# Linear attention in one fused block: scores on 32 rows per group of heads, sums with V as the weights, one mask in four on GpSimd

### What does this kernel compute?

```python
q = (jax.nn.elu(q) + 1.0) * scale            # 16 heads of 8 columns
k = jax.nn.elu(k) + 1.0
# in chunks of 32 rows, with S and Z carried from chunk to chunk:
attn = jnp.einsum('bhld,bhmd->bhlm', qi, ki) * causal
num = jnp.einsum('bhlm,bhme->bhle', attn, vi) + jnp.einsum('bhld,bhde->bhle', qi, S)
den = attn.sum(-1) + jnp.einsum('bhld,bhd->bhl', qi, Z)
S = S + jnp.einsum('bhmd,bhme->bhde', ki, vi)
Z = Z + ki.sum(axis=2)
...
out = num / jnp.maximum(den, 1e-06)[..., None]
return out @ W_out.T
```

### What was edited?

The scores of group g are now a matmul on the 32 rows that hold the group's heads, with K itself as weights; `kblk` and the mask `gm` are gone. A tile's four score matmuls stand together, in four banks. In the sums the operands change places: V, padded to 32 columns per head, is the weights, and the masked scores (128 columns) move; the four heads of a group write to four groups of 32 output partitions, so the result lies transposed. The state's share is four matmuls instead of one. ScalarE copies the transposed sums out of PSUM, four transposes per tile turn them back, and VectorE divides, now once per tile instead of once per sequence. Of a tile's four masks VectorE keeps three; for the fourth ScalarE copies the scores out and GpSimd multiplies by the mask. The order of work in all four loops is new, and the last layer-norm piece of a sequence moves one step later (`LA_TURN_LAG` is 3). The Q and K product now runs two sequences ahead. The diff, cut to its core:

```diff
+        VA, HW = LA_D + 1, 32
         neg = carve(BLK)
         ex = carve(BLK)
         qk = carve(2, BLK)
         qblk = carve(2, LA_PER_GROUP, LEN)
-        kblk = carve(2, LA_GROUPS, LEN)
-        va = carve(2, T, LA_HEADS * VA)
-        at = carve(4, LA_PER_GROUP, P)
+        va = carve(2, T, LA_HEADS * HW)
+        at_all = carve(T * LA_GROUPS * LA_PER_GROUP * P)
+        at = at_all.rearrange("p (t g j l) -> p t g j l", t=T, g=LA_GROUPS, j=LA_PER_GROUP)
...
+        NH = NB[:, :].rearrange("p (h c) -> p h c", c=HW)
...
             act.wait_ge(a_feat, i + 1)
-            act.wait_ge(a_nd, reached(G4 * (i - 1)))
+            act.wait_ge(a_nd, reached(T * (i - 1)))
             for j in range(LA_PER_GROUP):
                 ins = nc.scalar.activation(qblk[:, p, j, :], qk[:, p, 0:LEN], ACT.Copy, scale=hm[:, j:j + 1])
             ins.then_inc(a_qb, 1)
+
+        def la_scores_tensor(pe, i, p, t):
+
+            if t == 0:
+                pe.wait_ge(a_qb, i + 1)
+            pe.wait_ge(a_m, reached((G4 - 1) * (T * i + t)))
+            pe.wait_ge(a_me, reached(T * i + t))
             for g in range(LA_GROUPS):
-                nc.scalar.activation(kblk[:, p, g, :], qk[:, p, LEN:2 * LEN], ACT.Copy, scale=gm[:, g:g + 1])\
-                    .then_inc(a_kb, 1)
-
-        def la_scores_tensor(pe, i, p, g, t):
-
-            u = 2 * g + t
-            if u == 0:
-                pe.wait_ge(a_qb, i + 1)
-            if t == 0:
-                pe.wait_ge(a_kb, G4 * i + g + 1)
-            pe.wait_ge(a_m, reached(UNITS_A * i + u - 3))
-            nc.tensor.matmul(SC[u % 4][:, :], kblk[:, p, g, t * P:(t + 1) * P],
-                             qblk[:, p, :, t * P:(t + 1) * P], start=True, stop=True).then_inc(a_s, 1)
-
-        def la_mask_vector(dve, i, g, t):
-
-            u = 2 * g + t
-            tri4 = tri[:, :].rearrange("p (o l) -> p o l", o=1).to_broadcast([P, LA_PER_GROUP, P])
-            dve.wait_ge(a_s, UNITS_A * i + u + 1)
-            dve.wait_ge(a_nd, reached(G4 * i + g - 1))
-            nc.vector.tensor_tensor(at[:, u % 4, :, :], SC[u % 4][:, :].rearrange("p (j l) -> p j l", j=LA_PER_GROUP),
+                rows = slice(g * GROUP_ROWS, (g + 1) * GROUP_ROWS)
+                nc.tensor.matmul(SC[g][:, :], qk[rows, p, LEN + t * P:LEN + (t + 1) * P],
+                                 qblk[rows, p, :, t * P:(t + 1) * P], start=True, stop=True).then_inc(a_s, 1)
+
+        tri4 = tri[:, :].rearrange("p (o l) -> p o l", o=1).to_broadcast([P, LA_PER_GROUP, P])
+
+        def la_mask_vector(dve, i, t, g):
+
+            dve.wait_ge(a_s, G4 * (T * i + t) + g + 1)
+            dve.wait_ge(a_nd, reached(tiles_done(i - 1, t)))
+            nc.vector.tensor_tensor(at[:, t, g, :, :], SC[g][:, :].rearrange("p (j l) -> p j l", j=LA_PER_GROUP),
                                     tri4, ALU.mult).then_inc(a_m, 1)
 
+        def la_mask_scalar(act, i, t):
+
+            act.wait_ge(a_s, G4 * (T * i + t) + 1)
+            act.wait_ge(a_nd, reached(tiles_done(i - 1, t)))
+            nc.scalar.activation(at[:, t, 0, :, :], SC[0][:, :].rearrange("p (j l) -> p j l", j=LA_PER_GROUP), ACT.Copy)\
+                .then_inc(a_me, 1)
+
+        def la_mask_pool(pool, i, t):
+
+            wait_apart(pool, a_me, tiles_done(i, t), s_nhalf, 1)
+            nc.gpsimd.tensor_tensor(at[:, t, 0, :, :], at[:, t, 0, :, :], tri4, ALU.mult).then_inc(a_ma, 1)
...
-            nc.vector.tensor_tensor(state, STB, sm[:, :, :].rearrange("p h c -> p (h c)"), ALU.mult)\
-                .then_inc(a_state, 1)
-
-        def la_sums_tensor(pe, i, p, g):
-
-
-            if g == 0:
-                pe.wait_ge(a_o, reached(i))
-                pe.wait_ge(a_va, i + 1)
-            if g == 0:
-
-
+            dve.wait_ge(a_nd, reached(T * i))
+            nc.vector.tensor_tensor(state[:, :, 0:VA], STB, sm[:, :, :], ALU.mult).then_inc(a_state, 1)
+
+        def la_sums_tensor(pe, i, p, t):
+
+            pe.wait_ge(a_o, reached(T * i + t))
+            pe.wait_ge(a_va, i + 1)
+            if t == 1:
                 pe.wait_ge(a_state, i + 1)
-                nc.tensor.matmul(N[:, LA_HEADS * VA:2 * LA_HEADS * VA], qk[:, p, P:2 * P], state,
-                                 start=True, stop=False)
-            pe.wait_ge(a_m, UNITS_A * i + 2 * g + 2)
-            for t in range(T):
+                for g in range(LA_GROUPS):
+                    nc.tensor.matmul(NB[:, g * P:(g + 1) * P],
+                                     state[:, G4 * g:G4 * (g + 1), :].rearrange("p h c -> p (h c)"),
+                                     qk[:, p, P:2 * P], start=(g == 0), stop=False)
+            pe.wait_ge(a_m, (G4 - 1) * tiles_done(i, t))
+            pe.wait_ge(a_ma, tiles_done(i, t))
+            for g in range(LA_GROUPS):
                 for j in range(LA_PER_GROUP):
                     h = LA_PER_GROUP * g + j
-                    ins = nc.tensor.matmul(NH[:, t * LA_HEADS + h, :], at[:, (2 * g + t) % 4, j, :],
-                                           va[:, p, t, h * VA:(h + 1) * VA], start=False,
-                                           stop=(t == T - 1 and h == LA_HEADS - 1))
+                    ins = nc.tensor.matmul(NB[j * HW:(j + 1) * HW, g * P:(g + 1) * P], va[:, p, t, h * HW:(h + 1) * HW],
+                                           at[:, t, g, j, :], start=(t == 0 and g == 0), stop=(g == LA_GROUPS - 1))
             ins.then_inc(a_nd, 1)
 
-        def la_divide_vector(dve, i):
-            dve.wait_ge(a_nd, G4 * (i + 1))
+        def la_sums_scalar(act, i, t):
+            act.wait_ge(a_nd, tiles_done(i, t))
+            act.wait_ge(a_tn, reached(T * i + t))
+            nc.scalar.activation(nt, NB[:, :], ACT.Copy).then_inc(a_nt, 1)
+
+        def la_back_tensor(pe, i, t):
+            pe.wait_ge(a_nt, tiles_done(i, t))
+            for g in range(LA_GROUPS):
+                ins = nc.tensor.transpose(NB[:, g * P:(g + 1) * P], nt[:, g * P:(g + 1) * P], ident[:, :])
+            ins.then_inc(a_tn, 1)
+
+        def la_divide_vector(dve, i, t):
+            dve.wait_ge(a_tn, tiles_done(i, t))
             nc.vector.tensor_scalar(den, NH[:, :, LA_D], 1e-6, None, ALU.max).then_inc(a_den, 1)
-            dve.wait_ge(a_den, i + 1)
+            dve.wait_ge(a_den, tiles_done(i, t))
             nc.vector.reciprocal(rden, den).then_inc(a_rden, 1)
-            dve.wait_ge(a_rden, i + 1)
+            dve.wait_ge(a_rden, tiles_done(i, t))
             dve.wait_ge(a_ot, reached(i))
             nc.vector.tensor_tensor(
-                o.rearrange("p t (h c) -> p (t h) c", c=LA_D), NH[:, :, 0:LA_D],
-                rden.rearrange("p (h c) -> p h c", c=1).to_broadcast([P, T * LA_HEADS, LA_D]), ALU.mult)\
+                o[:, t, :].rearrange("p (h c) -> p h c", c=LA_D), NH[:, :, 0:LA_D],
+                rden.rearrange("p (h c) -> p h c", c=1).to_broadcast([P, LA_HEADS, LA_D]), ALU.mult)\
...
             def la_step(i, p):
+                la_mask_pool(pool, i, 0)
                 if not i_is(i, 0, 1):
-                    norm_pool(pool, 1, i - LA_LAG, 0)
+                    rstd_pool(pool, 1, i - LA_LAG, 0)
                 if i_is(i, 0):
                     pool.wait_ge(z_xnT, CHUNKS)
                 if not i_is(i, SEQS - 2, SEQS - 1):
                     pool_xT(pool, LA, i + 2, p)
+                if not i_is(i, 0, 1):
+                    residual_pool(pool, 1, i - LA_LAG)
+                la_mask_pool(pool, i, 1)
...
             def la_step(i, p):
                 more, live = not i_is(i, SEQS - 1, SEQS), not i_is(i, SEQS)
-                for g in range(LA_GROUPS):
-                    if g == 1 and not i_is(i, 0):
-                        la_divide_vector(dve, i - 1)
-                    if live:
-                        la_mask_vector(dve, i, g, 0)
-                    if g == 0 and live:
-                        la_state_vector(dve, i)
-                    if g == 1 and more:
-                        la_feat_vector(dve, i + 1, 1 - p, 0)
-                    if not i_is(i, 0, 1):
-                        run_piece(1, n1, g, i - LA_LAG, p)
-                    if live:
-                        la_mask_vector(dve, i, g, 1)
-                    if g == 2 and more:
-                        la_feat_vector(dve, i + 1, 1 - p, 1)
+                if not i_is(i, 0):
+                    la_state_vector(dve, i - 1)
+                    la_divide_vector(dve, i - 1, 0)
+                if not i_is(i, 0, 1, 2):
+                    run_piece(1, n1, 3, i - LA_TURN_LAG, 1 - p)
+                if live:
+                    for g in range(1, LA_GROUPS):
+                        la_mask_vector(dve, i, 0, g)
+                if not i_is(i, 0, 1):
+                    run_piece(1, n1, 0, i - LA_LAG, p)
+                if more:
+                    la_feat_vector(dve, i + 1, 1 - p, 0)
+                if not i_is(i, 0):
+                    la_divide_vector(dve, i - 1, 1)
+                if not i_is(i, 0, 1):
+                    run_piece(1, n1, 1, i - LA_LAG, p)
```

(171 more changed lines are left out.)

1 line of the change is left out of this document (removed).

### Where does the old version spend its time?

The page is one execution under the profiler, slowest core; times in us unless marked ns, Lnnn a source line. Parts: engine busy times, 40 slices in busy tenths (PEclk is TensorE's granted clock), DMA queues, the critical chain, the costliest instruction groups (busy, mean ns, idle before and its releaser), DMA issues.

```text
span 1386.3 us, 31477 instructions
## 1 busy us (share of the span) xinstructions
PE 1274.7 (92%) x10330; PEld 1053.6 (76%) x10330; DVE 998.4 (72%) x2481; ACT 774.6 (56%) x2324; POOL 522.6 (38%) x687
## 2 busy tenths in 40 slices
PE   3999999997898886899999999999999987899997
PEld 2777777766888886677777777777777765799997
DVE  5466666655788887668778877777787764788885
ACT  2233333312222221789889888888898886444442
POOL 3243333333444445445445444454454431111111
PEclk9999999986999998999999999999999998999999
DMA  8000000000000000000000000000000000000000
GB/s 267 1 1 1 0 0 0 0 1 1 2 1 0 0 0 1 2 2 2 2 1 2 1 0 0 0 0 0 0 0 0 1 1 1 1 12 11 11 11 17
DMA packets 14445, 12.30 MB, mean 9 GB/s; under 512 B 1922, under 2 KB 12708, under 8 KB 14116
## 3 DMA queue, kind: packets, MB, share of 16 engines
q1 hardware_dynamic: 14372, 11.35, 2.7%
HBM read 9.25 MB, written 2.10 MB: 8 GB/s over the span
## 4 chain that ended last, share of the span: by engine, by line
PE 59%; DVE 20%; issue 12%; POOL 4%; ACT 2%; DVEq 1%; POOLq 0%; ACTq 0%
PE bank L171 9%; PE bank L936 9%; PE bank L1030 8%; PE bank L528 8%; PE bank L477 7%; PE bank L1043 5%; PE bank L1001 4%; DVE work L1016 3%; PE bank L800 3%; DVE stat L278 2%; POOL rstd L345 2%; DVE work L1196 1%; DVE work L1188 1%; DVE yn L294 1%; PE bank L755 1%
## 5 line engine op out<-in xcount | busy, mean ns | idle before, releaser
L953 ACT ACTIVATE work<-bank,work 128x256 f32<-128x256 f32 x512 | 236.0, 473 | 67.1 <-DVE work L945 66.5
L945 DVE TENSOR_REDUCE work<-bank 128x2 f32<-128x512 f32 x256 | 164.2, 684 | 119.0 <-PE bank L936 119.0
L967 POOL TENSOR_TENSOR work<-work 128x512 f32<-128x512 f32 x64 | 66.5, 1040 | 291.6 <-DVE work L961 291.6
L919 POOL TENSOR_TENSOR work<-work 128x512 f32<-128x512 f32 x128 | 164.0, 1282 | 30.4 <-DVE work L911 20.6
L343 POOL TENSOR_SCALAR ve<-mv 128x2 f32<-128x2 f32 x128 | 28.5, 223 | 368.8 <-DVE mv L283 368.8
L973 ACT ACTIVATE work<-work 128x256 f32<-128x256 f32 x384 | 161.7, 510 | 0.0
L486 DVE TENSOR_TENSOR la_work<-bank,tri 128x512 f32<-128x512 f32 x128 | 87.8, 686 | 83.4 <-PE bank L477 83.3
L1001 PE MATMUL bank<-ident,work 128*128 128x128 f32 x1024 | 141.5, 280 | 5.3 <-POOL work L967 1.4
L1001 PEld LDWEIGHTS bank<-ident,work 128*128 128x128 f32 x1024 | 112.8, 142 | 37.4 <-issue 24.8
L800 PE MATMUL bank<-WrT,moe_work 128*128 128x128 f32 x1024 | 137.7, 278 | 0.7 <-POOL moe_work L777 0.7
L1030 PE MATMUL bank<-work 128*64 128x256 f32 x1024 | 127.4, 390 | 8.1 <-DVE work L1016 8.1
(11 more groups left out here) (170 smaller groups left out, 2922.7 us busy)
## 6 DMA issues: line engine op xcount, KB each, us to landing
X<-in_x SPq DMA_DIRECT2D x4, 512.0 KB, 6.1
wF<-in_L_ffn_h_w SPq DMA_DIRECT2D x2, 1024.0 KB, 9.8
out<-X SPq DMA_DIRECT2D x16, 128.0 KB, 1.8
w_qkv<-in_L_attn_w_qkv SPq DMA_DIRECT2D x1, 1536.0 KB, 9.1
WrT<-in_L_ffn_Wr SPq DMA_DIRECT2D x1, 1024.0 KB, 4.9
w_out<-in_L_attn_w_out SPq DMA_DIRECT2D x1, 512.0 KB, 10.4
wF<-in_L_ffn_w_w SPq DMA_DIRECT2D x2, 256.0 KB, 8.7
rope_sin<-in_rope_sin SPq DMA_DIRECT2D x1, 256.0 KB, 3.0
```

The costliest lines, as they stand in the source:

```text
L919: nc.gpsimd.tensor_tensor((QT if kind == "q" else KT)[:, p, a, :], rc[:, ru % 2, :], rs_[:, ru % 2, :], ALU.add).then_inc(c_rope, 1)
L945: nc.vector.tensor_reduce(nmax[:, QUAD * a + j, :], SB_[j][:, :].rearrange("p (t k) -> p t k", t=T), AX.X, ALU.max, negate=True).then_inc( ...
L953: ins = nc.scalar.activation(pr[:, a % 2, j, t, :], SB_[j][:, t * LEN:(t + 1) * LEN], ACT.Exp, bias=nmax[:, h, t:t + 1], accum_out=psum_[: ...
```

### What were the times without the change?

| | before |
|---|---|
| time, median of 3 runs | 1379.17 us (1378.25 to 1379.97) |
| the profiled execution's own time | 1388.25 us |
| its span in the trace | 1386.3 us |
| PE busy, of the span | 1274.7 us (92%) |
| DVE busy | 998.4 us (72%) |
| ACT busy | 774.6 us (56%) |
| POOL busy | 522.6 us (38%) |
| mean granted PE clock | 0.972 |

### What was predicted before the run?

TensorE was taken to bound the linear attention at 17.1 us per sequence, then VectorE: 9.1 us plus 3 us waiting, 12.2 us. Sixteen sequences save 78 us, fill and drain return 8: 1379 - 78 + 8, about 1310 us, range 1288 to 1360.

### Did it help?

Run time went down by 6.3%.

The changed kernel takes 1292.18 us (median of 4 runs, 1289.50 to 1295.21) against 1378.71 us for the kernel before in the same comparison: a ratio of 0.937, 95% interval 0.9352 to 0.9387, 86.5 us less. The spans of the two profiled executions differ by more, 1386.3 - 1290.4 = 95.9 us, because the profiled execution of the kernel before ran 9.5 us above its own median. Steps of the linear attention are therefore compared inside the traces, and totals by the timed runs.

What follows compares the result with a forecast made beforehand.

Steps and rivals of the forecast that it cites:

- The main cause: Linear attention: the chain of waits runs through TensorE, 17.1 us per sequence, which the new matmul shapes cut.
- The price of scores on 32 rows: Linear attention on TensorE: sixteen score records of twice the columns take about 16 x 0.126 = 2.0 us per sequence.
- The price of the sums: Linear attention on TensorE: 64 sum records would be 2 us per sequence, taken as 3 us for weight loads.
- TensorE's work per sequence: Linear attention: TensorE's work falls from about 17 to 8.6 us per sequence, leaving VectorE next.
- VectorE's busy time: Linear attention: 10.0 us per sequence, less two masks of 0.685 us, plus perhaps 0.5 us for division, leaves 9.1 us.
- the waiting: Linear attention: 3 us per sequence on top of VectorE's work, from the shared sums bank and ScalarE's block copies.
- the role of VectorE's load: Linear attention: VectorE is next after TensorE; its 9.1 us plus 3 us of waiting make 12.2 us per sequence.
- Fill and drain: Both ends of the linear attention: a longer fill and drain gives back about 8 us of the saving.
- The rival, TensorE's clock at half: Linear attention: clock at half throughout, TensorE's 8.6 us become 17.2, step about 18 us, about 1395 us; slower: chance 0.09.

### Why was the prediction right, and where it was off?

- **The main cause.** The forecast was that TensorE's time per sequence held the linear attention, and that matmuls running side by side would free it. That is what happened. Contracting the scores over all 128 rows again cost 58.2 us (1350.4 against 1292.2 us); letting the sums stay on one column group for four matmuls in a row cost 27.7 us (1319.9 us); with both undone the kernel took 1389.0 us, 10 us more than before the change. The two shapes on TensorE are the whole gain of 86.5 us; the new order and the moved mask without them bring none.
- **The price of scores on 32 rows** was put at 2.0 us per sequence from the softmax attention's matmuls, and is 2.14 us (two tiles of 1.07 us, 0.134 us per record instead of 0.43). The Trainium skill, "TensorEngine Tiling (Array Packing)", Key Properties, says that different tiles of the array can load weights and multiply in parallel. The trace agrees: with the four groups on rows of their own a tile's scores take 1.07 us, with all rows in use 3.43 us, 3.2 times as long.
- **Rows alone did not do it.** In the kernel before, K's 32 rows as weights in the old order gave a step of 34.81 us with the granted clock at half, and the kernel took 1654 us. At the full clock that would be 17.4 us, an estimate by halving, as against 17.2. What pays, by that estimate, is the neighbour on other rows, which only the new order of the scores gives.
- **The price of the sums** was put at 3 us and is 2.04 us; a quarter of the softmax attention's column-group record, 2 us, would have been right, and the allowance for weight loads was too much. A record takes 0.032 us in place of 0.107. Less than half of that comes from the operands' exchange: with the matmuls four in a row on one column group a record took 0.075 us.
- **TensorE's work per sequence** was put at 8.6 us, and TensorE is busy 69.62 of 80 us, 9.6 us per step. So TensorE, not VectorE, is still the busiest engine. The forecast took the 7.7 and 7.4 us of busy time in scores and sums off 17.1 us, but busy times of neighbouring groups overlap: from start to start the scores of one group of heads took 1.72 us before and its sums 1.71 us, four times each, 13.7 us per sequence and not 15.1.
- **VectorE's busy time** was put at 9.1 us per step and is 9.15 us.
- **The step that was off is the waiting**, put at 3 us per step and in truth 11.07 - 9.15 = 1.9 us. Those 1.1 us times 16 sequences are 18 us, as much as the distance from 1310 to 1292 us. What should fill it was named rightly: the sums' bank passes through copy, turn and division tile by tile, with ScalarE's block copies ahead of one copy. Making those copies twice lengthened a step at the full clock by 1.73 us, their own 1.74 us.
- **What was read wrongly is the role of VectorE's load.** The forecast made the step of VectorE's busy time and waits on top, so that two masks fewer were 1.37 us per step gained. With all eight masks back on VectorE the kernel took 1291.1 us, no more than with six. The waits shrank by what the masks added. The step is as long as a ring of hand-offs: state, sums, ScalarE's copy, turns back, division, features, ScalarE's block copies, copy, turns back, next state. TensorE's scores stand on it too, because in TensorE's order they come before the sums. It has no mask in it, takes about 11.07 us, and VectorE with eight masks, busy 94% of the stage, just fits into it with a step of 11.11 us.
- **Fill and drain** were to give back about 8 us; the drain grew from 28.7 to 35.9 us, by 7.2. By the timed runs, 16 steps that are 17.2 - 11.07 us shorter save 98 us and the kernel saved 86.5, so that some 11.6 us, an estimate, were given back in all.
- **The rival, TensorE's clock at half**, did not come: from 100 to 200 us the changed kernel had 1.00, with TensorE busy some 86%. But it was near. With the block copies made twice, 1.7 us more on ScalarE, TensorE waited 2.45 us in one piece in each step; the granted clock fell in nine of twelve steps, to 0.71 as the mean of one 10 us window, and those steps grew from 12.8 to 14.4 and 15.7 us. And the reason given for it, too little of a step at work, is not the whole of it: with K's 32 rows alone in the old order TensorE was busy all the time and had 0.50 in the trace.

### What carries over to other kernels?

Matmuls that use a part of the array's rows or columns pay in full only when their neighbours in TensorE's order use the other parts; put the groups next to each other and go round them, and check it by the time between records, not by the mean length of one. When an engine is freed, look for the ring of hand-offs that is left before moving work off the next busiest engine: what lies beside the ring buys slack, what lies on it costs its full length. Double one suspected piece to tell the two apart.

### What did the runs show of the hardware that was not expected?

- A trace can show TensorE busy without a pause and still at the lower of its two clocks. With score matmuls on 32 rows one after another, no neighbour on other rows, the granted clock was 0.50 (1.2 GHz) from the first of them, at 30.6 us, to the end of the stage, 16 steps of about 34.8 us, and the kernel took 1654 us. Records of other matmuls were as slow: the 16 sum records of a group took 206.62 - 203.35 = 3.27 us there and 1.71 us in the kernel before. The Trainium skill, "TensorE: Matmul & The Clock Gate", What's actually happening, says that the clock follows how busy TensorE has been of late; busy as the profile draws it does not suffice for that here. The same 32-row matmuls in four row groups at a time had 1.00 from 100 to 200 us of the changed kernel. The cause stays open, and three more runs of the slow kernel, just as long, have a mean clock of 0.988 to 0.989 on record, where the traced one has 0.817.
- A sum record of 128 columns with 32 columns of weights takes 0.075 us even with four matmuls in a row on one column group, where 128 columns of weights and 9 moving columns took 0.107 us: the exchange of operands saved 0.032 us per record with hardly any running side by side.
